# A four-layer graph network on eight cores: a resequenced kernel with adj and its square turned on TensorE, wider hops and a re-divided attention

### What is the reference?

```python
# x: (32, 256, 128) f32, adj: (256, 256) f32, shared by all graphs
h = relu(layernorm(x)); x = x + L0(h)      # hops with adj^T and its square, relu
h = relu(layernorm(x)); x = x + L1(h)      # gated recurrence, 5 steps
h = relu(layernorm(x)); x = x + L2(h)      # attention
h = relu(layernorm(x)); x = x + L3(h)      # three hops

def L0(X):   # hops x1 = A^T X, x2 = 2 A^T x1 - X, for the same A twice
    return relu(concat([X, x1, x2, x1, x2]) @ Theta1 + bias)
def L1(h):
    for _ in range(5):
        m = adj @ h; av = concat([m, m]); u3 = h @ u3_w.T + u3_b
        z = sigmoid(av @ w3_w.T + w3_b + u3); r = sigmoid(av @ w4_w.T + w4_b + u3)
        hv = tanh(av @ w5_w.T + w5_b + (r * h @ u5_w.T + u5_b))
        h = (1 - z) * h + z * hv
    return h
def L2(x):   # gamma = beta = adj
    e = (x @ a_i)[:, :, None] + (x @ a_j)[:, None, :]
    e = (e - mean(e)) * rsqrt(var(e) + 1e-14) * adj + adj
    e = where(e >= 0, e, 0.2 * e)
    return sigmoid(softmax(e, axis=1) @ x)
def L3(x):   # hops adj x, adj^2 x, adj^3 x, for the same adj twice
    return einsum("bnik,iok->bno", stack([x, *hops, *hops]), weight_1)
```

### Which lines change?

- Loads: x, adj and the output are laid out by partition on the host, so that each load and store is contiguous within a partition; adj comes in two halves with a semaphore each; the transposed adj is loaded late, for the attention alone.
- The transposed adj of the hops is made by four TensorE transposes (`turn_adj`), and the transposed square (`power1`) by four transposes of the square in place of twelve products; for that ScalarE copies the square from PSUM.
- adj and its square lie side by side, so that graphs 1 to 3 of the first layer (`hop0`) and all of the last (`hop3`) make two hops in matmuls of 512 columns; their sums are copied from PSUM in one pass.
- Statistics: one `bn_stats` over the two blocks interleaved gives both blocks' mean and sum of squares, and the aggregation is gone. var_eps of layers 2 and 3 moves from GpSimd to VectorE.
- Attention: layer 2's normalised rows are made with relu by ScalarE (`rows2`) from a scale and a bias (`shrink2`, GpSimd) instead of by GpSimd; the shift is added (`raised`) and the slope applied (`leaky`) by ScalarE; VectorE's multiply by adj takes the row maximum along, and slope and bias of both blocks' maxima are done in one small operation each.
- The bias row's tiles are cleared to 128 partitions, the waking matmuls are 8 and not 11, and the turns of all engines are put in a new order.

```diff
-WAKES = 11
+WAKES = 8
 TENSOR = """
-    wake@0 power0@1 turn0:0@2 power0_rest hop0_a:0@3 hop0_a_low:0 out0:0@4 power1@5 hop0_b:0@6 turn0:1@7 hop0_a:1@0
...
+    wake@0 turn_adj@0 turn0:0@2 hop0_a@1 power0@7 power0_rest hop0_a_low out0:0@2 turn0:1@0 power1@7 turn0:3@5
+    hop0_b@3 hop0:1@6 hop0_low:1 out0_hops:0 out0:1@1 turn0:2@5 out0_hops:1 hop0:2@3 hop0_low:2 hop0:3@4 turn1:0@1
...
-                sp.dma_start(adj_nat[:], adj.rearrange("(t p) w -> p t w", p=P)).then_inc(adj_landed, 16)
-                sp.dma_start(adj_tr[:], adj_t.rearrange("(t p) w -> p t w", p=P)).then_inc(adj_t_landed, 16)
+                for t in range(NT):
+                    sp.dma_start(adj_nat[:, t, :], adj[:, t * N:(t + 1) * N]).then_inc(adj_landed[t], 16)
...
+                sp.dma_start(adj_tr.rearrange("p t n -> p (t n)"), adj_t).then_inc(adj_t_landed, 16)
...
                 def stats_of(layer, source, ready):
                     def step(g, k):
+
                         dve.wait_ge(*ready(g))
-                        for t in range(NT):
-                            last = dve.bn_stats(tiles(stats[layer][g], t, 6), tiles(source[g], t))
-                        last.then_inc(stats_set[layer], 1)
-                    return step
-
-                def aggr_of(layer):
-                    def step(g, k):
+                        dve.bn_stats(moments_of[layer][g], source[g].rearrange("p (t f) -> p f t", t=NT)).then_inc(stats_set[layer], 1)
+                    return step
...
-                        dve.scalar_tensor_tensor(tiles(scores[g], t, N), bank("row", g)[:, 0:N], shift[g][:, t:t + 1], adj_tr[:, t, :],
-                                                 ALU.add, ALU.mult).then_inc(scores_set[t], 1)
...
                         mine = tiles(scores[g], t, N)
+                        dve.wait_ge(raised_set[t], at(f"raised_t{t}", g))
+                        dve.wait_ge(adj_t_landed, 16)
+                        dve.tensor_tensor_reduce(mine, mine, adj_tr[:, t, :], 1.0, LOWEST, ALU.mult, ALU.max,
+                                                 accum_out=top[g][:, t:t + 1]).then_inc(scores_set[t], 1)
...
-                        dve.scalar_tensor_tensor(mine, mine, LEAK, mine, ALU.mult, ALU.max).then_inc(leaky_set[t], 1)
...
-                        dve.tensor_reduce(top[g][:, t:t + 1], tiles(scores[g], t, N), AX.X, ALU.max).then_inc(top_set[t], 1)
...
+                    dve.scalar_tensor_tensor(peak[g], top[g], LEAK, top[g], ALU.mult, ALU.max).then_inc(peak_set, 1)
...
+                def square_copy(g, k):
+                    act.wait_ge(power_sum[0], 1)
+                    act.activation(adj2.rearrange("p t n -> p (t n)"), bank("power0"), ACT.Copy).then_inc(adj2_set, 1)
...
+                def rows2_step(g, k):
+
+                    act.wait_ge(shrink2_set, at("shrink2", g))
+                    for t in range(NT):
+                        last = act.activation(tiles(rows2[g], t), tiles(x2[g], t), ACT.Relu, bias=shrink2[g][:, t:t + 1], scale=rstd[2][g][:, t:t + 1])
+                    last.then_inc(rows2_set, 1)
...
+                        act.activation(tiles(scores[g], t, N), bank("row", g)[:, 0:N], ACT.Identity, bias=shift[g][:, t:t + 1]).then_inc(raised_set[t], 1)
...
+                        act.activation(mine, mine, ACT.Prelu, alpha=LEAK).then_inc(leaky_set[t], 1)
...
+                def turn_adj(g, k):
+                    out = take("turn_adj", 0, 0, adj_t_lo_set, 1)
+                    pe.wait_ge(ident_set, 1)
+                    for t in range(NT):
+                        pe.wait_ge(adj_landed[t], 16)
+                        for r in range(NT):
+                            last = pe.transpose(out[:, r * N + t * P:r * N + (t + 1) * P], adj_nat[:, t, r * P:(r + 1) * P], ident[:])
+                    last.then_inc(adj_t_sum, 1)
...
                 def power1(g, k):
                     out = take("power1", 0, 0, power_lo_set[1], 1)
-                    pe.wait_ge(adj_lo_set, 1)
-                    pe.wait_ge(adj_t_lo_set, 1)
-                    node_product(out, adj_nat_hi, adj_tr_hi, True)
-                    node_product(out, adj_nat_hi, adj_tr_lo, False)
-                    node_product(out, adj_nat_lo, adj_tr_hi, False).then_inc(power_sum[1], 1)
+                    pe.wait_ge(ident_set, 1)
+                    pe.wait_ge(adj2_set, 1)
+                    for t in range(NT):
+                        for r in range(NT):
+                            last = pe.transpose(out[:, r * N + t * P:r * N + (t + 1) * P], adj2[:, t, r * P:(r + 1) * P], ident[:])
+                    last.then_inc(power_sum[1], 1)
...
-                def hop3_a_low(g, k):
+                def hop3(g, k):
+                    out = take("hop3", g, k, hops3_set, at("hops3", g))
+                    pe.wait_ge(power_lo_set[1], 1)
                     pe.wait_ge(h3_hi_set, at("h3_hi", g))
-                    hop_high(out[:, 0:N], h3_hi[g], adj_tr_hi, adj_tr_lo, True)
+                    hop_high(out, h3_hi[g], both_tr_hi, both_tr_lo, True)
```

More of the change, by code:

```diff
@@ L56 @@
[L56 to L65, removed]
@@ new lines @@
+    m_lo:2.3 lift:3.1 rh:1.3 state:3.1 rh:2.3 kept:1.3 lift:1.3 ht_lo:3.2 state:1.3 kept:2.3 lift:2.3 m_lo:3.2
+    ht_lo:1.4 spread:0 state:2.3 square:0 rh:3.2 m_lo:1.4 variance:0 kept:3.2 ht_lo:2.4 shift:0 lift:3.2 state:3.2
+    rh:1.4 scores_t0:0 m_lo:2.4 scores_t1:0 ht_lo:3.3 kept:1.4 lift:1.4 peak:0 state:1.4 rh:2.4 nbias:0 m_lo:3.3
+    x2:1 kept:2.4 stats2:1 lift:2.4 var_eps2:1 state:2.4 inv_t0:0 rh:3.3 values_t0:0 x2:2 inv_t1:0 stats2:2
+    values_t1:0 var_eps2:2 power2_lo kept:3.3 lift:3.3 state:3.3 x3:0 spread:1 square:1 ht_lo:3.4 variance:1
@@ new lines @@
+    stats3:0 var_eps3:0 shift:1 m_lo:3.4 scores_t0:1 scores_t1:1 rh:3.4 peak:1 spread:2 nbias:1 square:2 h3_lo:0
+    kept:3.4 variance:2 lift:3.4 state:3.4 inv_t0:1 shift:2 values_t0:1 x2:3 inv_t1:1 stats2:3 values_t1:1
+    var_eps2:3 scores_t0:2 scores_t1:2 peak:2 nbias:2 x3:1 stats3:1 var_eps3:1 inv_t0:2 values_t0:2 result:0
+    spread:3 inv_t1:2 square:3 values_t1:2 variance:3 h3_lo:1 shift:3 x3:2 scores_t0:3 scores_t1:3 stats3:2 peak:3
+    nbias:3 var_eps3:2 inv_t0:3 values_t0:3 inv_t1:3 values_t1:3 result:1 h3_lo:2 x3:3 stats3:3 var_eps3:3 h3_lo:3
@@ L91 @@
[L91 to L95, removed]
@@ L101 @@
[L101 to L105, removed]
@@ L106 @@
-    attend_t0:0@5 column:1@3 turn:3.4@4 attend_t1:0 row:1@0 var:1@7 adj:3.4@6 adj_low:3.4 u3:3.4@1 w4:3.4 w4_low:3.4
-    w5:3.4@2 turn2:2@3 w34:3.4 u5:3.4 column:2@5 turn3:0@4 hop3_a:0@7 back:3@6 var:2@0 attend_t0:1@3 row:2@1 out3:0@2
-    hop3_c:0@5 attend_t1:1 hop3_a_low:0 hop3_b:0@4 out3_a:0 turn2:3@6 out3_b:0 out3_c:0 column:3@0 row:3@5 var:3@1
-    attend_t0:2@3 turn3:1@7 attend_t1:2 hop3_a:1@4 hop3_b:1@6 out3:1@2 hop3_c:1@0 hop3_a_low:1 out3_b:1 out3_a:1
-    attend_t0:3@1 out3_c:1 attend_t1:3 turn3:2@7 hop3_a:2@3 hop3_b:2@5 hop3_c:2@6 hop3_a_low:2 out3:2@4 out3_b:2
@@ new lines @@
+    adj_low:2.0 adj:0.1@0 adj_low:0.1 w34:1.0 u5:1.0 u3:0.1@6 w4:0.1 w4_low:0.1 u3:2.0@3 w4:2.0 w4_low:2.0 w34:0.1
+    w5:0.1@2 u5:0.1 w5:2.0@5 turn:1.1@1 w34:2.0 u5:2.0 out0_hops:3 turn:0.2@4 adj:1.1@6 adj_low:1.1 adj:0.2@3
+    adj_low:0.2 u3:0.2@4 turn:2.1@2 u3:1.1@1 w4:1.1 w4:0.2 w4_low:0.2 w4_low:1.1 adj:2.1@5 adj_low:2.1 w34:0.2
+    w5:0.2@6 u5:0.2 w34:1.1 turn1:3@3 u3:2.1@7 w4:2.1 w4_low:2.1 w5:1.1@0 u5:1.1 adj:3.0@4 turn:0.3@1 w34:2.1
+    adj_low:3.0 w5:2.1@3 u5:2.1 adj:0.3@5 adj_low:0.3 u3:3.0@6 w4:3.0 turn:1.2@2 w4_low:3.0 u3:0.3@0 w4:0.3 w5:3.0@1
@@ new lines @@
+    w4_low:0.3 adj:1.2@3 turn:2.2@7 adj_low:1.2 w5:0.3@4 w34:0.3 u5:0.3 u5:3.0 w34:3.0 u3:1.2@5 w4:1.2 w4_low:1.2
+    adj:2.2@0 adj_low:2.2 w5:1.2@3 turn:0.4@6 w34:1.2 u3:2.2@2 u5:1.2 w4:2.2 w4_low:2.2 turn:3.1@7 adj:0.4@1
+    adj_low:0.4 w5:2.2@4 w34:2.2 u3:0.4@5 w4:0.4 w4_low:0.4 u5:2.2 adj:3.1@3 adj_low:3.1 turn:1.3@0 w5:0.4@6 w34:0.4
+    u5:0.4 u3:3.1@7 w4:3.1 w4_low:3.1 adj:1.3@2 turn:2.3@5 adj_low:1.3 w5:3.1@4 back:0@3 w34:3.1 adj:2.3@6
+    adj_low:2.3 u5:3.1 u3:1.3@3 w4:1.3 w4_low:1.3 u3:2.3@7 w4:2.3 w4_low:2.3 w5:1.3@0 w34:1.3 u5:1.3 turn2:0@1
@@ new lines @@
+    turn:3.2@6 w5:2.3@5 w34:2.3 u5:2.3 adj:3.2@2 adj_low:3.2 turn:1.4@6 column:0@3 u3:3.2@1 w4:3.2 w4_low:3.2
+    adj:1.4@0 adj_low:1.4 w34:3.2 turn:2.4@3 var:0@6 w5:3.2@4 u5:3.2 u3:1.4@5 w4:1.4 w4_low:1.4 row:0@7 adj:2.4@1
+    adj_low:2.4 w5:1.4@3 turn:3.3@6 w34:1.4 u5:1.4 u3:2.4@0 w4:2.4 w4_low:2.4 adj:3.3@1 adj_low:3.3 w5:2.4@4 w34:2.4
+    back:1@5 u5:2.4 u3:3.3@6 w4:3.3 w4_low:3.3 power2@2 back:2@1 w5:3.3@3 w34:3.3 u5:3.3 attend_t0:0@5 turn2:1@4
+    attend_t1:0 column:1@0 turn:3.4@2 turn2:2@1 var:1@7 adj:3.4@6 adj_low:3.4 row:1@2 u3:3.4@0 w4:3.4 w4_low:3.4
@@ L112 @@
+    column:2@7 w5:3.4@5 w34:3.4 u5:3.4 turn3:0@7 var:2@3 row:2@4 hop3:0@1 back:3@6 hop3_low:0 hop3_c:0@5
+    attend_t0:1@7 attend_t1:1 out3:0@6 out3_hops:0 turn2:3@0 out3_c:0 column:3@5 attend_t0:2@7 row:3@0 var:3@4
```

(84 more changed lines are left out.)

283 lines of the change are left out of this document (136 added, 147 removed).

### What did one profiled run look like?

The page is one execution under the profiler, slowest core; times in us unless marked ns, Lnnn a source line. Parts: engine busy times, 40 slices in busy tenths (PEclk is TensorE's granted clock), DMA queues, the critical chain, the costliest instruction groups (busy, mean ns, idle before and its releaser), DMA issues.

```text
span 123.8 us, 2650 instructions; the slowest of 8 cores (120.5 to 123.8 us)
## 1 busy us (share of the span) xinstructions
PE 114.5 (93%) x838; PEld 107.1 (87%) x838; DVE 91.9 (74%) x299; ACT 73.2 (59%) x197; POOL 51.2 (41%) x109
## 2 busy tenths in 40 slices
PE   7859999999999999999999999997986998989991
PEld 7758999999998998999999899985866998988990
DVE  0259877477889989589899889999997839976201
ACT  4144384488766797688677857658446036554430
POOL 5206994542224324210425523336683536242500
PEclk9995999999999999999999999999997569999999
DMA  3896000000000000000000000000000000101011
GB/s 73 185 290 222 5 5 0 0 3 0 0 8 0 3 0 0 5 0 0 0 8 0 0 0 0 5 0 0 0 0 5 5 0 9 33 0 48 0 42 42
DMA packets 3497, 3.09 MB, mean 25 GB/s; under 512 B 507, under 2 KB 3100, under 8 KB 3484
## 3 DMA queue, kind: packets, MB, share of 16 engines
q1 hardware_dynamic: 3484, 2.92, 8.7%
HBM read 2.40 MB, written 0.52 MB: 24 GB/s over the span
## 4 chain that ended last, share of the span: by engine, by line
PE 69%; issue 8%; DVE 7%; POOL 6%; DMA 4%; ACT 4%; SPq 0%; POOLq 0%; ACTq 0%; DVEq 0%
PE psum L744 14%; PE psum L757 9%; PE psum L762 7%; PE psum L763 7%; PE psum L751 6%; PE psum L767 6%; PE psum L737 6%; PE psum L905 6%; PE psum L777 4%; DMA adj_nat<-adj 4%; POOL rstd L345 2%; POOL y L360 2%; PE psum L949 2%; PE psum L842 1%; DVE state L491 1%
## 5 line engine op out<-in xcount | busy, mean ns | idle before, releaser
L367 POOL TENSOR_TENSOR state_lo<-state,state_hi 128x256 fp32r<-128x256 f32 x20 | 15.3, 766 | 30.4 <-ACT state_hi L649 30.3
L762 PE MATMUL psum<-m_hi,gate_hi 128*128 128x256 f32 x60 | 18.9, 318 | 0.7 <-ACT r_gate L662 0.6
L763 PE MATMUL psum<-m_hi,gate_lo 128*128 128x256 f32 x60 | 16.7, 280 | 0.0
L767 PE MATMUL psum<-m_lo,gate_hi 128*128 128x256 f32 x60 | 16.5, 287 | 0.0
L762 PEld LDWEIGHTS psum<-m_hi,gate_hi 128*128 128x128 f32 x60 | 11.3, 189 | 1.3 <-ACT r_gate L662 0.8
L905 PE MATMUL psum<-rh,gate_u 128*128 128x256 f32 x40 | 12.2, 387 | 0.0
L345 POOL TENSOR_TENSOR rstd<-var_eps,minus_half 128x2 f32<-128x2 f32 x16 | 11.5, 718 | 0.5
L657 ACT ACTIVATE m_hi<-psum 128x256 fp32r<-128x256 f32 x20 | 7.5, 382 | 6.9 <-PE psum L751 6.8
L763 PEld LDWEIGHTS psum<-m_hi,gate_lo 128*128 128x128 f32 x60 | 11.3, 189 | 0.1
L666 ACT ACTIVATE z_gate<-psum,gate_b 128x256 f32<-128x256 f32 x20 | 9.4, 472 | 3.0 <-PE psum L767 2.9
L473 DVE SCALAR_TENSOR_TENSOR rh<-r_gate,state 128x256 f32<-128x256 f32 x20 | 9.2, 461 | 2.6 <-ACT r_gate L662 2.5
(11 more groups left out here) (154 smaller groups left out, 345.1 us busy)
## 6 DMA issues: line engine op xcount, KB each, us to landing
x<-x SPq DMA_DIRECT2D x4, 128.0 KB, 6.3
gate_raw<-gates SPq DMA_DIRECT2D x1, 512.0 KB, 7.1
out<-x SPq DMA_DIRECT2D x4, 128.0 KB, 1.8
weight_raw<-weight SPq DMA_DIRECT2D x1, 448.0 KB, 5.8
theta_raw<-theta SPq DMA_DIRECT2D x1, 320.0 KB, 6.3
adj_nat<-adj SPq DMA_DIRECT2D x1, 256.0 KB, 4.6
adj_tr<-adj_t SPq DMA_DIRECT2D x1, 256.0 KB, 4.8
bias_rows<-bias SPq DMA_DIRECT2D x1, 33.0 KB
```

The lines of the kernel that those rows point to most:

```text
L367: pool.tensor_tensor(state_lo[g], state[g], state_hi[g].bitcast(F32), ALU.subtract).then_inc(state_lo_set, 1)
L762: pe.matmul(out, gate_hi[:, which, :], v_hi, start=start, stop=False, skip_group_check=True)
L763: return pe.matmul(out, gate_lo[:, which, :], v_hi, start=False, stop=False, skip_group_check=True)
L767: return pe.matmul(out, gate_hi[:, which, :], v_lo, start=False, stop=False, skip_group_check=True)
```

### What were the times without the change?

| | TensorE | weight loads | VectorE | ScalarE | GpSimd |
|---|---|---|---|---|---|
| busy us | 114.5 | 107.1 | 91.9 | 73.2 | 51.2 |
| share of the span | 93% | 87% | 74% | 59% | 41% |

### What was expected?

The prediction took TensorE to bound the kernel, with gains only at both ends: 124.1 - 1.8 (start) - 1.6 (end) - 0.4 (hops) = 120.3 us, set at 120.0 us for the last graph's shorter chain, range 117.2 to 122.2.

### Faster or slower?

Faster: a run takes 4.7% less time than it did.

The changed kernel takes 118.4 us (median of 4 runs, 117.96 to 118.99 us) against 124.31 us; the ratio is 0.9527, 95% interval 0.9473 to 0.958, so it is faster by about 5.9 us. The 124.31 us are a median of four executions, one of them at 135.0 us in a slower state of the chip that the ratio leaves out; without it the median is 124.14 us. The profiled execution spans 116.2 us on its slowest core, core 2.

The account below looks back on a forecast made before the run.

Parts of the forecast that it names:

- Less idle and less low clock at the end, 1.6 us: From 90 to 100 us, where VectorE and GpSimd chains set the time: less TensorE idle and low clock, credited 1.6 us.
- The recurrence there stays as it is: TensorE's recurrence, from 15 to 80 us, is left as it is by the change; no gain was credited.
- busy without a gap: From 15 to 80 us TensorE was said to have no idle, at full clock.
- The start, 1.8 us: Start and transposed square: 1.4 us off for products, 0.6 us back for transposes, 1.0 us for the earlier start.
- The square by transposes: In power1, four transposes replace twelve products of 1.44 us: 1.4 us taken off, 0.6 us put back.
- Wider hops, 0.4 us: Fewer, wider hop matmuls stream as many columns; 0.4 us credited, as an estimate.
- The longer hand-over eats part: After 80 us, longer hand-over between ScalarE and VectorE takes an unsized part of about 6 us freed on VectorE.
- The way to the other side: Rival: ScalarE's work and hand-overs leave TensorE waiting in the last two graphs' attention, 125.5 us; slower had chance 0.03.

### Why was the prediction right in its time and partly wrong in its terms?

The forecast was 120.0 us (117.2 to 122.2), faster; measured were 118.4 us, ratio 0.9527 (0.9473 to 0.958).

**The main cause.** VectorE's attention and statistics became lighter, and all engines' turns were ordered for that. Neither was enough as it was tried. With the attention's shift, slope and maximum put back on VectorE, in the new order, the kernel took 0.9997 of the time before: the whole gain was gone, though part of that may be the place of the three operations, one behind the other in one turn. With that re-division alone in the old order it took 1.0101, and with the new order but the old attention, statistics and products 1.037. The statistics' single pass is worth 2.0 us in the new order (ratio 0.9685 without it), the maximum taken along with the multiply about 1.2 us (0.9627 without it). These do not add up to the gain, since each was measured in an order made for the others: the attention, the statistics and the products cost about 7.9 us when put back one at a time and 10.5 us together.

**The way it works.** In the last 30 to 35 us, from the last hop of the recurrence on, TensorE had 5.44 us without work before and 3.71 us after, on cores at full clock, and 7.08 us with the attention back on VectorE. In that last kernel it waited 1.3 us there for `rh`, and 0.8 us for `ht_lo` some 9 us before that stretch; both are operations of the recurrence that had their inputs but stood in VectorE's list behind another graph's longer attention turn. The Trainium skill, "PSUM — Partial Sum Buffer", section "Engine vs sequencer instructions", has the queues of ScalarE, VectorE and GpSimd as strict FIFO; by that rule a longer turn delays all that stands behind it, and the trace agrees with those 1.3 and 0.8 us.

In the kernel before, the longest named waits at the end were others: 1.7 us in three waits for rows that GpSimd normalises. They are gone in the changed kernel, and that is about as much as the idle there fell. With the attention re-divided in the old order 1.3 us of them stayed, which fits that VectorE's relief by 3.5 us gave TensorE nothing there. GpSimd's own part in layer 2 is not the cause, as putting it back in the new order changed nothing (0.9508); what removed the waits, the order, the lighter statistics ahead of them or the small step `var_eps` that moved from GpSimd to VectorE, was not tried one by one.

**"Less idle and less low clock at the end, 1.6 us."** The direction held and the size was too small: this was the mis-sized term. From the last recurrence hop to the end the time went from 32.6 to 29.5 us at full clock, 3.1 us, and from 35.0 to 29.5 us on the slowest cores, 5.5 us, of which 2.4 us are the clock. Of the 3.1 us, 1.7 are less idle; the other 1.4 are less busy time of TensorE (27.16 to 25.79 us on core 7), which the prediction did not have. Merging the hops gives 0.2 us of that (25.98 us with pairs). The rest comes with the new order, as it is there in every kernel that has this order and a core at full clock (25.8 to 26.3 us) and not in the old order with the lighter attention (27.21 us); why is not shown. Before, core 6 had a mean clock of 0.71 from 90 to 100 us behind slices in which TensorE was 7, 9 and 8 tenths busy; after, no core fell under 0.99 in the last stretch. The Trainium skill, "TensorE: Matmul & The Clock Gate", section "Part 1: The HAM clock gate", says that the throttled state is the default and activity releases it; the traces agree so far, as the kernels with more idle in this stretch showed 0.86 to 0.95 on some cores. Which core falls at the same idle they do not show.

**"The recurrence there stays as it is."** Wrong by 2.3 us. From its first to its last hop it went from 66.4 to 64.1 us. About 0.9 us of that is idle (1.48 to 0.54 us on core 7), which came back in whole or in part when the attention (1.46 us idle), the statistics (1.14 us) or the maximum (0.84 us) was undone. The rest is mostly work that the new order had done before, a transposition and a hop of graph 3, and so no gain of its own: it now stands in the start. Called "busy without a gap", this stretch did have VectorE 86% busy (57.06 of 66.4 us), and lighter work on VectorE still paid there.

**"The start, 1.8 us."** The square by transposes was credited with 0.8 us; with the twelve products and the 256-column hops put back, the middle one of the cores at full clock began the recurrence after 21.4 us instead of 20.5 us, which agrees as far as the scatter of the cores lets one see. Over the eight cores of the profiled executions the middle start came 1.5 us earlier (22.2 to 20.7 us), on the slowest core it did not, 22.6 us against 22.4 us. Two things stand in the trace of that core, core 2. In its first 9 us, VectorE and TensorE in order of time:

```profile
7.22 0.43 DVE L443 BATCH_NORM_STATS2 moments_of<-x 128x6 f32<-128x256 f32 x1 [1.56 <-DMA x<-x]
7.57 0.74 DVE L408 TENSOR_TENSOR both_lo<-adj_nat,both_hi 128x256 fp32r<-128x256 f32 x2
...
8.37 0.58 PE L783 MATMUL psum<-both_hi,h_hi 128*128 128x256 f32 x1 [1.66 <-DVE both_lo L408]
```

ScalarE had rounded adj by 6.45 us, but in VectorE's list graph 1's statistics stand ahead of adj's low part. VectorE was idle for 1.56 us until that graph's x had landed, and TensorE's first hop waited 1.66 us. That x was in by 5.46 us on the quickest core and by 7.22 us here, so the new order ties the start to a transfer that scatters by 1.8 us. But this explains the lesser part. Core 5 waited as long (1.62 us, to 6.83 us), had its first hop at 7.97 us, only 0.4 us earlier, and began the recurrence 2.0 us earlier, at 20.6 us. What it had and core 2 had not is the clock from 8 to 14 us, core 2 and then core 5:

```profile
8.00:14.00 6.00, 5.63 (x25) 5.30 (x25) 4.09 (x10) 1.81 (x5) 5.02 (x11) 0.50 0.63 208
8.00:14.00 6.00, 5.59 (x39) 4.80 (x40) 5.43 (x12) 2.68 (x7) 5.49 (x10) 1.00 0.59 191
```

In the same 6 us, and as busy, TensorE issued 25 matmuls at half clock and 39 at full clock. Before that, from 4 to 8 us, it was busy for 1.20 us on core 2 and 1.64 us on core 5. The prediction named the low clock there (0.78 from 10 to 15 us before) and gave it no term.

**"Wider hops, 0.4 us."** Too much: put back with the products, they moved the end by 0.1 us and the recurrence by nothing.

**"The longer hand-over eats part."** It had no number, and its price was not measured by itself. In the new order it is small: VectorE's multiplies waited 0.3 us in all for ScalarE's shift.

**The way to the other side**, ScalarE's added work leaving TensorE waiting at about 125.5 us, did not happen in the new order, but in the old one something like it did. With shift and slope moved the ratio was 1.0101, with 0.8 us of TensorE's waits for attention values that waited for ScalarE's exponentials; with the rows of layer 2 moved too it was 1.043. That last move is worth nothing in the new order either way (0.9508 with the rows back on GpSimd).

**Right in its time, by some luck.** The start (1.8 us) and the hops (0.4 us) were credited more than the slowest core showed, the end (1.6 us) and the recurrence (nothing) less. The errors cancelled in part.

**What stays open.** The statistics alone in the old order, the new loads, and a searched order for each part alone were not tried, so the share of order and work is not split further than this. In both kernels on the old order ScalarE's new turns were placed by hand, and with the attention back on VectorE a block's three operations stood together in one turn; other placings may cost less.

### What carries over to other kernels?

Where engines work through fixed lists, a lighter engine and the order of the turns are one change: here moving work in an order made for the old durations lost 1 to 4%, and the new order with the old durations lost 3.7%, in the placings that were tried. Look in the bottleneck's idle stretches for waits on short operations that had their inputs but stood behind another graph's turn, and size the gain of removing such idle with the clock that it costs, from a core that kept full clock and one that did not. Don't place an operation that waits for a late transfer ahead of one that the bottleneck needs next: here TensorE waited up to 1.66 us for it. What moving it behind gives was not tried.

### What did the runs show of the hardware that was not expected?

- One statistics pass over two interleaved blocks of 128 costs 434 ns. Two passes of 278 ns and two aggregations of 159 ns, which read as many elements, take 0.48 and 0.25 us as pairs, since the two of a pair overlap: added up they would be 0.44 us more, in the trace they are 0.3 us more.
- A maximum taken along with a multiply costs 422 ns and an accumulator read of 82 ns, against 439 and 420 ns as two operations.
- Matmuls of 512 columns were hardly a gain over pairs of 256 in fp32r: the end of the kernel took 29.6 us with 214 matmuls (pairs) and 29.5 us with 190.
- At a granted clock of 0.50 TensorE issued 25 matmuls of this kernel in 6 us, at 1.00 39 of them, and its busy time was the same (5.63 and 5.59 us): busy time alone does not show a low clock.
- The parametric slope on ScalarE beside exponentials and tanh took 422 ns a block and brought no second table load:

```profile
L613 ACT ACT_TABLE_LOAD x1 | 1.3, 1283 | 0.7 <-PEq L1097 0.7
```
